# Attention: fold and sums of a unit as one block of narrow matmuls

### What does this kernel compute?

```python
# x (4, 1024, 512), ctx (4, 2048, 384), 16 heads of 32
q = layernorm(x) @ Wq + bq                 # per head 1024 x 32
k = ctx @ Wk + bk                          # per head 2048 x 32
v = ctx @ Wv + bv
attn = softmax(clip(q @ k.T * 32 ** -0.5, -10000, 10000))
x = x + tanh(g_xattn) * ((attn @ v) @ Wo + bo)
x = x + tanh(g_ffn) * ffn(layernorm(x))
```

### Which lines change?

The fold and all six sums are issued as one block at the end of the step at lag 13, behind that step's scores and keys. The wait for GpSimd's sums moves there too. ScalarE's gather stays at lag 14, but goes from the middle of the step to its start, ahead of the exponentials. The step at lag 14 has no narrow matmuls of its own any more.

```diff
-    TURN, KEYS, PV, SUMS, FOLD = 7, 8, (11, 12), 13, 14
-    TAIL = FOLD + 1 - QT
+    TURN, KEYS, PV, FOLD, GATHER = 7, 8, (11, 12), 13, 14
+    TAIL = GATHER + 1 - QT
...
             def fold_values(base, slot):
 
-                unit, lane, r = unit_at(base, slot, SUMS)
+                unit, lane, r = unit_at(base, slot, FOLD)
                 if unit is None or r:
                     return
                 pe.wait_ge(partial_done, unit + 1)
+                pe.wait_ge(gp_added, GP_ADDS * (unit + 1))
                 pe.matmul(ps[0:D, 7, :], A["fold"][:, :], partial[:, :], start=True, stop=True)
                 for g in range(1, 4):
                     mm = pe.matmul(ps[D * g:D * (g + 1), 7, :], ones[:, :], probT[lane % 2][:, KVT - 5 + g, :],
                                    start=True, stop=False)
                 mm.then_inc(partial_read, 1)
-
-            def last_sums(base, slot):
-                unit, lane, r = unit_at(base, slot, FOLD)
-                if unit is None or r:
-                    return
-                pe.wait_ge(gp_added, GP_ADDS * (unit + 1))
                 for g, tile in ((1, probT[lane % 2][:, KVT - 1, :]), (2, gp_sum[lane % 2][:, 0, :]),
                                 (3, gp_sum[lane % 2][:, 1, :])):
                     mm = pe.matmul(ps[D * g:D * (g + 1), 7, :], ones[:, :], tile, start=False, stop=True)
...
                 values(base, slot, PV[1], (2, 3))
-                fold_values(base, slot)
-                last_sums(base, slot)
                 scores(base, slot, 2)
                 scores(base, slot, 3)
                 keys(base, slot, 2)
                 keys(base, slot, 3)
                 project_at(base, slot, (2, 3))
+                fold_values(base, slot)
...
             def step(base, slot):
+                gather(base, slot)
                 exps(base, slot, 0)
                 exps(base, slot, 1)
                 copy_partial(base, slot)
                 copy_maxima(base, slot)
-                gather(base, slot)
```

More of the change, by code:

```diff
@@ L903, in gather @@
             def gather(base, slot):
-                unit, lane, r = unit_at(base, slot, FOLD)
+                unit, lane, r = unit_at(base, slot, GATHER)
                 if unit is None or r:
@@ L907, in gather @@
                 act.wait_ge(fold_done, unit + 1)
-                heads_before = (BODY * base + (slot - FOLD) // QT) // HALVES if isinstance(base, int) else \
-                    BUFS * base + (slot - FOLD) // PER_HEAD
+                heads_before = (BODY * base + (slot - GATHER) // QT) // HALVES if isinstance(base, int) else \
+                    BUFS * base + (slot - GATHER) // PER_HEAD
                 need(act, stored[lane % 2], 64 * heads_before)
```

### What did one profiled run look like?

How to read it: one execution, slowest core, us unless ns; L and a number is a source line. 1 busy time by engine, 2 the same in 40 slices (tenths; PEclk the granted TensorE clock), 3 DMA queues, 4 the chain that set the end, 5 groups by cost and what they waited for, 6 DMA issues and landing times. The chain is left out here.

```text
span 3065.2 us, 50985 instructions
## 1 busy us (share of the span) xinstructions
PE 2958.2 (97%) x14950; PEld 1792.3 (58%) x14950; DVE 2152.3 (70%) x3162; ACT 1632.5 (53%) x2967; POOL 1834.8 (60%) x882
## 2 busy tenths in 40 slices
PE   8999979999999999999999999999979799999999
PEld 6888754444444444444444444444437577777777
DVE  5555557777777777777777777777748787777775
ACT  3222226666666666666666666666631444444443
POOL 4655638888888888888888888888853000000000
PEclk9999979999999999999999999999989799999999
DMA  5666762222122222212222221222158200000000
GB/s 201 226 233 220 234 205 47 59 62 58 46 62 62 49 55 62 61 44 62 62 51 53 62 61 43 62 62 53 43 142 281 110 28 28 28 28 25 17 14 28
DMA packets 142418, 255.27 MB, mean 83 GB/s; under 512 B 18971, under 2 KB 61043, under 8 KB 135157
## 3 DMA queue, kind: packets, MB, share of 16 engines
q1 hardware_dynamic: 142324, 254.13, 29.3%
HBM read 162.32 MB, written 91.23 MB: 83 GB/s over the span
## 5 line engine op out<-in xcount | busy, mean ns | idle before, releaser
L947 DVE TENSOR_REDUCE at_half_max<-ps 128x1 f32<-128x1024 f32 x1024 | 1216.4, 1219 | 462.4 <-PE ps L740 456.7
L740 PE MATMUL ps<-k_stack,q_stack 96*128 96x512 f32 x2048 | 706.2, 427 | 16.9 <-issue 13.0
L759 PE MATMUL ps<-q_stack,k_stack 98*128 98x512 f32 x2048 | 657.0, 402 | 1.3 <-ACT probT L885 1.0
L885 ACT ACTIVATE probT<-ps 128x512 f32<-128x512 f32 x1024 | 536.2, 603 | 229.1 <-PE ps L759 229.0
L885 ACT ACTIVATE at_probT<-ps 128x512 f32<-128x512 f32 x1024 | 536.5, 603 | 220.2 <-PE ps L759 220.2
L740 PEld LDWEIGHTS ps<-k_stack,q_stack 96*128 96x128 f32 x2048 | 349.5, 191 | 494.9 <-issue 327.6
L605 POOL TENSOR_TENSOR at_gp_sum<-at_gp_sum,probT 128x1024 f32<-128x1024 f32 x256 | 610.2, 2384 | 21.4 <-ACT probT L885 0.4
L605 POOL TENSOR_TENSOR at_gp_sum<-at_gp_sum,at_probT 128x1024 f32<-128x1024 f32 x256 | 609.6, 2381 | 21.2
L759 PEld LDWEIGHTS ps<-q_stack,k_stack 98*128 98x128 f32 x2048 | 385.1, 188 | 173.7 <-ACT probT L885 53.0
L1497 POOL TENSOR_TENSOR x_keep<-x_keep,b_half 128x2048 f32<-128x2048 f32 x8 | 37.5, 4684 | 545.0 <-DVE x_keep L1520 545.0
L1550 DVE SCALAR_TENSOR_TENSOR ff_acc<-ps,s_t,ff_acc 128x512 f32<-128x512 f32 x384 | 288.0, 750 | 20.3 <-DVE ff_acc L1550 0.5
(11 more groups left out here) (199 smaller groups left out, 3877.4 us busy)
## 6 DMA issues: line engine op xcount, KB each, us to landing
k_stack<-kT_hi SPq DMA_DIRECT2D x128, 256.0 KB, 4.9
kT_hi<-pi_out_hi SPq DMA_DIRECT2D x16, 1024.0 KB, 4.4
kT_lo<-pi_out_lo SPq DMA_DIRECT2D x16, 1024.0 KB, 6.7
v_heads<-pi_v_out SPq DMA_DIRECT2D x16, 1024.0 KB, 10.5
q_stack<-qT_hi SPq DMA_DIRECT2D x128, 128.0 KB, 3.4
k_stack<-kT_lo SPq DMA_DIRECT2D x64, 256.0 KB, 4.3
v_head<-v_heads SPq DMA_DIRECT2D x64, 256.0 KB, 5.1
pi_c_in<-in_ctx_dram SPq DMA_DIRECT2D x16, 768.0 KB, 9.9
```

What stands on the lines that cost most here:

```text
L740: mm = pe.matmul(ps[:, n, :], q_stack[buf][0:PARTS, rows], k_stack[buf][0:PARTS, BANK * n:BANK * (n + 1)], start=True, stop=True)
L759: pe.matmul(ps[:, key_bank(lane, kv), :], k_stack[buf][0:rows, P * kv:P * (kv + 1)], q_stack[buf][0:rows, q:q + BANK], start=True, stop=Tr ...
L885: act.activation(probT[lane % 2][:, kv, :], src, ACT.Exp).then_inc(exp_done, 1)
L947: dve.tensor_reduce(dst, src, AX_X, ALU.max).then_inc(max_done, 1)
```

### How long did it take before?

| what | value |
| --- | --- |
| median of 3 runs | 3061.96 us (3056.42 to 3062.79) |
| profiled execution, its span | 3066.97 us, 3065.2 us |
| busy: PE, DVE, ACT, POOL | 97%, 70%, 53%, 60% |
| scores (L740), one matmul each of 128x512 | 2048, busy 706.2 us |
| keys (L759) | 2048, busy 657.0 us |
| values (L793) | 4096, busy 248.5 + 246.2 us |
| row maxima (L947), VectorE | 1024, mean 1219 ns |
| exponentials (L885), ScalarE | 2048 in two groups of 1024, mean 603 ns |
| gather (L911), ScalarE, 1000 to 2000 us | 71, mean 587 ns |

### What happened to the run time?

The edit hardly moved the run time (-0.27%).

The changed kernel takes 3052.38 us (median of nine runs, 3048.9 to 3056.82) beside 3061.96 us: a ratio of 0.9973, 95% interval 0.9963 to 0.9983. It is faster by 9.6 us, where 30 us were forecast.

What follows compares the result with a forecast made beforehand. TensorE was taken to bound the attention stage: 38 us saved over 128 units, less 8 us of waits, net 30 us less than before, giving 3032 us, 8 times in 10 between 3016 and 3052 us.

Steps and rivals of the forecast that it cites:

- a saving of 0.30 us per unit on TensorE: Per unit: one of four pairs of wide-narrow switches, 0.20 us, and a block's run-out, 0.1 us, disappear; 38 us in all.
- the term for the waits: TensorE waits for the first reduce around the wide-only step behind the new block: 0.06 us per unit, 8 us in all.
- The tie: Wide-only step behind the new block takes 1.95 us; its first reduce, needed by the next step's scores, also 1.95 us.
- The gather, feared as the way to a slower kernel: Gather before exponentials delays them 0.59 us; key banks pass it on; unit 0.29 us longer, 37 us more; slower 0.07.

### Why the prediction missed

The forecast was 3032 us (3016 to 3052), from a saving of 0.30 us per unit on TensorE less 0.06 us of waits. The change brought 9.6 us: 3052.38 us, just outside the range. The direction was right and the saving nearly so; the term for the waits was far too small: 0.06 us forecast, 0.32 us more than before in the runs.

- **The saving was there.** With both VectorE's reduces and ScalarE's exponentials halved, the kernel with the merged block had a unit of 13.60 us and the one without it 13.96 us. The difference, 0.36 us per unit, is what merging saves when these waits are gone; the forecast had 0.30. It is made of the shorter block, 0.13 us (1.85 us instead of 1.00 and 0.99), and of one switch less from wide to narrow matmuls and back, the other 0.23 us. On the switch the Trainium skill, page "TensorEngine Tiling (Array Packing)", section "Key Properties", says that changing the tiling mode drains TensorE. The trace agrees that a switch costs time: a wide pair takes 0.46 to 0.47 us among wide pairs, 0.56 to 0.57 us next to a narrow block. That a drain is the reason is not shown by it: wide scores that had waited, among wide pairs and not next to a narrow block, took 0.56 to 0.57 us as well.
- **The main cause of the small gain: the scores wait for VectorE's row maxima.** The narrow block that went away had also given VectorE time: each step had one, and two reduces take 2.35 us. Now there are six wide pairs in a row, twice in a unit, and the third pair of scores in each needs the banks of the first. In one of these places the scores started at 1510.67 us, and the reduce they waited for had ended about 1510.61. With only the reduces halved, the changed kernel took 3025.14 us, 27 us less, and its unit fell from 14.05 to 13.82 us. The same edit left the unit of the kernel before at 14.09 us. So this wait belongs to the new order. Between these two kernels with halved reduces the merged block saved 31 us (3056.46 less 3025.14), about the 30 us forecast; that they are so near is in part luck, as a larger saving and a wait for ScalarE that the forecast did not have offset each other.
- **The step of the forecast that failed** is "that is a tie, so I take 0.06 us of wait per unit". The tie was read rightly: the reduce ended about 1.99 us after the first scores of the wide-only step (1508.62 to 1510.61), and the scores that needed it were due after 1.98. But it was looked for in that one place; the scores at the end of the merged block's own step meet the same wait (they started at 1505.65, 0.55 us behind the keys before them instead of 0.47). And the price of 0.06 us was worked out from no row. At 1510.67 a wait of 0.07 us cost about 0.17: the scores came 0.07 us late, and then took 0.57 us instead of 0.47. With them the weight load was held up: in the changed kernel the load of the waiting scores started with its matmul (both 1510.67); with the reduces halved it started 0.23 us ahead (1511.18 for 1511.41), and the scores took 0.46 us. That the late load is what costs the 0.10 us fits these rows, but was not tested by itself. The Trainium skill, page "TensorE: Matmul & The Clock Gate", section "Step-by-step: what each phase is for", says that TensorE pulls weight loads ahead of matmuls in flight where the row groups do not conflict or the load goes to the background weight buffer, so that the next weights load while a matmul runs. The trace agrees where nothing waits, and here the load that had to wait was not ahead.
- **Behind the reduce stands ScalarE.** The forecast had no wait for it in its sum. Halving the exponentials alone brought the changed kernel to 3046.48 us, and the two stretches of six pairs stayed at about 3.18 us; so it was not what held them. With the reduces halved as well, halving the exponentials took the time from 3025.14 to 2994.05 us. In a row of wide pairs without waits TensorE makes two keys every 0.93 us, and the exponentials of two take ScalarE some 0.97 us (0.48 to 0.49 us from start to start), so over six keys ScalarE would fall behind; that this is how its wait arises is argued from these distances. The gather, feared as the way to a slower kernel, did not do it: as the forecast had said, ScalarE was idle when it came, and the exponentials behind it waited 0.21 us for their keys.
- **The sum.** Against 13.60 us with both halved, the changed kernel's unit holds 0.45 us of waits: 0.23 go with the reduces, 0.22 more when the exponentials are halved too. The kernel before held 0.13 us (14.09 less 13.96), none of it gone with the reduces alone. The waits grew by 0.32 us, 0.23 by VectorE and 0.09 by ScalarE taken off in this order; the saving is 0.36, and 0.04 us remain, 5 us in 128 units. Of the other 4.6 us of the measured 9.6 no run here shows the source. With both halved, the stretch from the first scores to the last fold was 45.5 us shorter with the merged block, which is what its units make (126 times 0.36), so a saving outside the units did not show there.

### What carries over to other kernels?

When a bottleneck engine alternates between two kinds of work, ask what the other engines do during each kind before taking one out: the narrow block was also the time in which VectorE caught up. For each buffer that is reused, write down when its reader ends and when its next writer would start in the new order, in every step that the move touches. Do not take a tie for free: here a reduce that ended at the moment when the next scores were due made them 0.07 us late and cost 0.17 us. Halving the suspected engine's work, with and without the change, tells such a wait from a general slowness. The count of waits in a profile does not: with halved reduces the scores' loads of the kernel before ended more idle times on the reduce (189 instead of 71 in 1,000 us), and its unit stayed at 14.09 us.

### What did the runs show of the hardware?

A wait on TensorE cost more than its length: scores that came 0.07 us late took 0.57 us instead of 0.47 as well, with a weight load that started with its matmul and not ahead of it. Between 510 and 2150 us a stretch of six pairs took 3.18 us (median) with these waits and 2.99 to 3.00 us with reduces and exponentials halved. A float32 reduce of 128x1024 from PSUM took 1219 ns, of 128x512 0.69 us; an exponential of 128x512 took 603 ns, with 0.48 to 0.49 us from start to start in a row.
